# Ternary weights' preparation one beat earlier, and unread matmuls in two of TensorE's waits

**Trace summary.** The page is one execution under the profiler, slowest core; times in us unless marked ns, Lnnn a source line. Parts: engine busy times, 40 slices in busy tenths (PEclk is TensorE's granted clock), DMA queues, the critical chain, the costliest instruction groups (busy, mean ns, idle before and its releaser), DMA issues.

```text
span 1277.4 us, 22263 instructions
## 1 busy us (share of the span) xinstructions
PE 1192.4 (93%) x6218; PEld 570.5 (45%) x6218; DVE 1148.5 (90%) x3129; ACT 1110.7 (87%) x1840; POOL 1111.1 (87%) x1249
## 2 busy tenths in 40 slices
PE   1888999999999999999999999999999999999963
PEld 1434444444444444444444444444444444444421
DVE  5566999999999999999999999999999999999886
ACT  4847999999999989999898999989999999899864
POOL 5677999998999999999999999999999999998862
PEclk9989999999999999999999999999999999999985
DMA  8344778887887788788887888898787788887543
GB/s 259 82 91 75 142 157 165 155 152 157 160 166 156 155 158 168 150 161 157 162 150 159 157 164 154 162 158 155 157 164 158 157 157 164 154 158 140 108 99 91
DMA packets 399020, 191.39 MB, mean 150 GB/s; under 512 B 347056, under 2 KB 347184, under 8 KB 398896
## 3 DMA queue, kind: packets, MB, share of 16 engines
q1 hardware_dynamic: 381488, 156.41, 58.5%
q0 software_dynamic: 17408, 33.56, 16.4%
HBM read 38.90 MB, written 33.55 MB: 57 GB/s over the span
## 4 chain that ended last, share of the span: by engine, by line
DVE 35%; POOL 29%; PE 15%; issue 12%; DMA 4%; ACT 3%; POOLq 0%; DVEq 0%; SPq 0%; ACTq 0%
POOL dx L834 5%; PE UU L530 5%; POOL rs L804 4%; PE YY L547 4%; PE AL L530 4%; POOL dx L841 3%; DVE FF L400 3%; POOL rs_y L849 3%; DVE st_f L417 3%; DVE YY L388 3%; DVE st_y L395 3%; DVE xt L454 3%; DVE z L380 3%; POOL WC_raw L830 3%; POOL w L823 3%
## 5 line engine op out<-in xcount | busy, mean ns | idle before, releaser
L530 PE MATMUL UU<-nT,WBT 128*128 128x512 f16 x1512 | 351.8, 383 | 9.8 <-DMA nT<-n 5.6
L547 PE MATMUL YY<-WCT,hT 128*128 128x512 f16 x1536 | 355.3, 381 | 0.0
L530 PE MATMUL AL<-nT,WaT 128*128 128x512 f16 x1536 | 352.4, 379 | 0.0
L530 PEld LDWEIGHTS UU<-nT,WBT 128*128 128x128 f16 x1512 | 148.7, 99 | 192.0 <-DVE hf L371 9.6
L530 PEld LDWEIGHTS AL<-nT,WaT 128*128 128x128 f16 x1536 | 150.3, 98 | 181.3
L804 POOL TENSOR_TENSOR rs<-ve,pw 128x4 f32<-128x4 f32 x142 | 169.5, 1194 | 57.2 <-DVE ve L447 50.4
L547 PEld LDWEIGHTS YY<-WCT,hT 128*128 128x128 f16 x1536 | 145.8, 98 | 153.6 <-issue 3.4
L845 POOL TENSOR_TENSOR hT<-hf,hT 128x512 f16<-128x512 f32 x128 | 179.1, 1399 | 12.0 <-ACT hT L710 12.0
L812 POOL TENSOR_TENSOR n<-n 128x512 f16<-128x512 f32 x128 | 173.9, 1359 | 13.1 <-ACT n L734 10.3
L834 POOL TENSOR_TENSOR dx<-dx,Dbc 128x512 f32<-128x512 f32 x128 | 162.4, 1269 | 1.8 <-ACT dx L746 1.8
L371 DVE TENSOR_TENSOR_SCAN hf<-al,hf,UU 128x512 f32<-128x512 f32 x120 | 152.5, 1271 | 0.1
(11 more groups left out here) (136 smaller groups left out, 2245.7 us busy)
## 6 DMA issues: line engine op xcount, KB each, us to landing
xt<-in_L_attn_x_dram SPq DMA_DIRECT2D x128, 256.0 KB, 3.3
dx<-bCb POOLq DMA_DIRECT2D x64, 512.0 KB, 5.6
out_dram<-ob SPq DMA_DIRECT2D x128, 256.0 KB, 3.3
nT<-n SPq DMA_TRANSPOSE x128, 3.1
zT<-z SPq DMA_TRANSPOSE x128, 3.4
qT<-q SPq DMA_TRANSPOSE x128, 4.1
hf<-in_L_attn_W_B_w_dram SPq DMA_DIRECT2D x4, 256.0 KB, 5.8
hf<-in_L_attn_W_alpha_w_dram SPq DMA_DIRECT2D x4, 256.0 KB, 6.3
```

The source lines that it names most:

```text
L530: last = nc.tensor.matmul(bk[:, :], WT[:, wh, c, (a % G) * P:(a % G + 1) * P], nT[:, i_par, nh, c, :], start=p == 0 and c == 0, stop=p == ...
L547: last = nc.tensor.matmul(YY[n % 2][:, :], hT[:, par, hh, c, i * P:(i + 1) * P], WCT[:, wh, c, :], start=c == 0 and hh == 0 and wh == 0, s ...
```

**Timings so far.**

- median of 3 runs: 1284.16 us
- profiled execution: 1279.2 us, span 1277.4 us
- mean granted TensorE clock: 0.982 of full speed
- busy share PE, DVE, ACT, POOL: 93%, 90%, 87%, 87%
- chain that ended last, by engine: DVE 35%, POOL 29%, PE 15%, issue 12%
- granted clock, 50 to 55, 65 to 70, 85 to 90 us: 0.67, 0.69, 0.74
- granted clock, 90 to 95 us: 0.92
- granted clock, 100 to 1200 us: 1.00 in each stretch read
- TensorE busy, 110 to 120 us: 6.44 of 10 us
- TensorE busy, 200 to 1100 us: 891.31 of 900 us

**Task.**

```
x  = L0_attn_x                                  # 2 x 8192 x 512, f32
xn = layernorm(layernorm(x)) * ln_w + ln_b
a  = sigmoid(xn @ W_alpha.T + b_alpha);  u = xn @ W_B.T + b_B
h[t] = a[t] * h[t-1] + u[t]                     # along 8192 positions
y  = h @ W_C.T + b_C + D * layernorm(x)
x  = x + layernorm(y)
z  = layernorm(x) @ Hadamard(512)
q  = 4-bit quantization of z, row by row
wq = tern(W) * scale;  scale = mean |W| of a row;  tern = +1, 0, -1 at a threshold of scale/2
x  = x + layernorm(q @ wq.T)
```

**Change tried.** The ternary weights' steps move from beats 9 to 13 to beats 8 to 12 on VectorE, TensorE and ScalarE. In beats 6 and 8 TensorE gets 9 and 22 matmuls of 128x128 by 128x512 f16 into bank FF1, whose results nobody reads; they read WBT, which is complete by then. In beat 6 they stand ahead of the matmul that `wc_scale` waits for.

```diff
# VectorE
                 elif s == 8:
                     wc_low()
-                elif s == 9:
                     tern_scales()
                     tern(0)
-                elif s == 10:
+                elif s == 9:
                     tern(1)
                     tern(2)
-                elif s == 11:
+                elif s == 10:
                     tern(3)
# TensorE
+            def idle_work(count):
+                pe.wait_ge(w_hi, 3 * C)
+                for _ in range(count):
+                    nc.tensor.matmul(FF1[:, :], WBT[:, 0, 0, 0:P], WBT[:, 0, 0, :], start=True, stop=True)
...
                 elif s == 6:
+                    idle_work(9)
                     common_top()
+                elif s == 8:
+                    idle_work(22)
+                elif s == 10:
+                    turns_of(3 * C, 3 * C + 2)
                 elif s == 11:
-                    turns_of(3 * C, 3 * C + 2)
+                    turns_of(3 * C + 2, 4 * C)
                 elif s == 12:
-                    turns_of(3 * C + 2, 4 * C)
-                elif s == 13:
                     row_turn()
# ScalarE
+                elif s == 9:
+                    diagonal()
                 elif s == 10:
-                    diagonal()
+                    tern_out(0, 2)
                 elif s == 11:
-                    tern_out(0, 2)
+                    tern_out(2, C)
                 elif s == 12:
-                    tern_out(2, C)
-                elif s == 13:
                     row_out()
```

**After the run.** The edit hardly moved the run time (-0.48%).

| | before | changed |
|---|---|---|
| median | 1280.67 us (6 runs) | 1275.04 us (6 runs) |
| lowest to highest | 1278.22 to 1285.81 | 1273.69 to 1278.2 |
| profiled execution, span | 1279.2, 1277.4 us | 1274.1, 1272.3 us |
| mean granted clock | 0.982 | 0.979 |

The ratio is 0.9952, 95% interval 0.9931 to 0.9973. The changed kernel is faster by 5.6 us of the medians; timed again on another occasion it had a ratio of 0.9933 (0.9915 to 0.9951). Of the 18 runs of the kernel before that stand beside the last two experiments, two were in a slow state (1443.94 and 3274.44 us) and are left out of the ratios and medians given there.

The account below looks back on a forecast made before the run. It took the first 125 of 1277 us, where the pipeline fills and engines wait for one another, as the place to save. Savings of 7.1 us less 1.5 us gave 5.6 us net, hence 1278.5 us, range 1271 to 1286.

Parts of the forecast that it names:

- The warm clock: TensorE's U projection sets after the 2.14 and 5.60 us waits: unread matmuls keep the clock at 2.4 GHz, saving 1.7 and 1.5 us.
- The third wait: TensorE's 2.70 us wait for VectorE's scan behind two ternary columns: moving one a beat earlier shrinks it by 1.5 us.
- its slow set: The 12 matmuls behind that 2.70 us wait, 4.45 us against 2.75 warm: the slowness goes with the wait, saving 1.7 us.
- The row's wait: Beat 14, TensorE: the 0.69 us wait for the ternary scales' row goes.
- The 1.5 us taken off: Deduction from 7.1 us for VectorE's scales beside the low part in beat 8 and ScalarE's wait for turns in beat 10.
- The feared slower outcome: Beats 8 and 10: added work makes 3 us TensorE waits, each with a 1.7 us slow set; 1288 us; slower chance 0.08.
- A microsecond saved early is one off the end: First 125 us: each microsecond saved there comes off the end, since the beats after it follow in order.

Follow-up runs that it names:

- the last two experiments: Scales' row alone back in beat 13 of the changed kernel, ratio 0.994; scales' row alone moved to beat 12 in the kernel before, ratio 0.9963.

**Why the sum was right and its terms were not.**

In what follows, a beat is one round of the pipeline, a set is the 12 matmuls of one projection (2.75 us when warm), and the row is the ternary scales' row, which TensorE turns (`row_turn`) and ScalarE copies out (`row_out`). The unread matmuls are the nine of beat 6 and the 22 of beat 8. The shift is the rest of the change, the ternary steps a beat earlier.

**The main cause.** Before, ScalarE waits for turns of TensorE at the end of beat 12 (the last ternary columns) and again at the end of beat 13 (the row). The change leaves only one of these two beats with such a wait, beat 12, and that is most of its gain. With only the row moved into beat 12 of the kernel before, so that beat 13 is free, the kernel took 1277.0 us against 1281.46, ratio 0.9963 (0.995 to 0.9975). The whole change gave 0.9952 (0.9931 to 0.9973). With the row of the changed kernel back in beat 13, so that beat 12 is the free one, the ratio was 0.994 (0.9916 to 0.9965). So it seems to count that one of the two beats is free; which one makes no difference that was measured. The other kernels fall in line. Where both beats kept the wait, the ratio was 1.0001 (only the unread matmuls added) and 0.9986 (only VectorE's steps moved); in every kernel with one of them free it was 0.9971 or lower. The whole change with both beats held again was not built.

The traces suggest what each costs. At the end of beat 13, before, ScalarE idles 4.52 us until the row is turned. Then z, VectorE's low part of it and the rest of beat 14 are late, and TensorE pays later, in waits for the transposed q:

```profile
120.44 0.60 ACT L662 ACTIVATE swbc<-FF 128x512 f32<-128x512 f32 x1 [4.52 <-PE FF L492]
...
121.55 0.71 ACT L702 ACTIVATE z<-WC_raw,rs 128x512 f16<-128x512 f32 x1
```
```profile
140.01 1.02 PE L559 MATMUL FF<-ternT,qT 128*128 128x512 f16 x4 [0.51 <-DMA qT<-q]
...
149.08 1.03 PE L559 MATMUL FF<-ternT,qT 128*128 128x512 f16 x4
...
159.10 1.02 PE L559 MATMUL FF<-ternT,qT 128*128 128x512 f16 x4 [0.77 <-DMA qT<-q]
```

These are ScalarE's and TensorE's timelines of the kernel before. The lengths of the first four beats from the first ternary product, as differences of such starts, were 9.10, 9.82, 9.07 and 10.02 us before, and 9.08, 9.08, 9.08 and 9.11 in the changed kernel. Over six beats that is 1.65 us. To it come 0.72 us at the row itself (from its turn to the matmul behind it, 121.09 - 119.35 = 1.74 us before, 102.79 - 101.77 = 1.02 after). The length of ScalarE's idle time is not the price: in the changed kernel with the row back in beat 13 it was 2.64 us, and the same two long beats followed (9.81 and 10.03 us). In the changed kernel itself it was 2.77 us, a beat earlier, and none followed:

```profile
112.27 0.60 ACT L672 ACTIVATE swbc<-FF 128x512 f32<-128x512 f32 x1 [2.64 <-PE FF L491]
```
```profile
102.86 0.60 ACT L672 ACTIVATE swbc<-FF 128x512 f32<-128x512 f32 x1 [2.77 <-PE FF L491]
```

The first of these lines is of the kernel with the row back, the second of the changed kernel.

At the end of beat 12 the price is another: z comes late, its transpose takes 6.0 us to land instead of 3.0, and TensorE waits 3.5 us ahead of the Hadamard product of beat 13. That wait stood in both kernels (3.56 and 3.46 us) and was gone in the one whose beat 12 was free, where the transposes of z landed in 3.0 us; a wait of 0.80 us came in its place. The traces offer a reason, not tested: GpSimd's 512 KB transfer of dx. In the kernel before, in the changed one and in the five other kernels that kept this wait at 3.5 us it was issued 0.7 to 0.8 us ahead of that transpose of z, which took 6.0 us each time. Where it was issued 2.2 us ahead (only the row moved) the transpose took 4.6 us and TensorE waited 2.12 us, and where it was issued 2.0 us behind (beat 12 free) the transpose took 3.0 us. The chain of waits of the changed kernel has the piece (start us, length us, what):

```profile
102.86 0.04 ACT swbc L672
...
104.04 0.65 ACT z L713
...
104.71 0.70 DVE z L379
...
105.43 6.02 DMA zT<-z
...
111.59 0.61 PE XH L593 x8
```

**The warm clock, 3.2 us for the unread matmuls: failed as a term of its own.** The forecast took each slow set behind a wait for a loss that unread matmuls would save. The lengths were right within 0.2 us: nine took 2.11 and 22 took 4.91 us, and in the changed kernel the sets of beats 7 and 9 were warm. With the unread matmuls alone put into the kernel before, the time stayed (ratio 1.0001, 0.9986 to 1.0016). The step that failed is that a slow set seen in one execution is one that all executions pay for. The set of beat 7 was slow in the profile of the kernel before, and was warm in the profiles of all four other kernels that had no unread matmuls ahead of it (one of them behind the same wait, 2.15 us), so the 1.7 us were mostly not the nine's to save. Beat 9 is another matter. In four profiles with nothing in its wait (5.6 to 7.0 us) the set took 4.26 to 5.28 us. With the 22 it was warm in the four profiles where 0.91 to 1.89 us of the wait were left ahead of it, and took 4.26 and 4.45 us in the two where 2.22 us were left. On top of the shift the unread matmuls probably do count: the shift alone had 0.9971 (0.9959 to 0.9983), the whole change 0.9952 (0.9931 to 0.9973) and, timed again, 0.9933 (0.9915 to 0.9951). These were timed on three occasions and not side by side, and the whole change without the nine had 0.9967 (0.9953 to 0.998), so this is not settled. A likely reason that they showed nothing alone is in that kernel's profile: it was 1.9 us ahead at beat 11, then a set of beat 13 was slow that was warm before (3.71 us), and the third ternary product came behind a wait of 2.26 us, with another slow set after it (3.55 us). This was read from one execution, the longest of its kernel, and not tested.

**The third wait, 1.5 us, and its slow set, 1.7 us: the wait right in mechanism, the sum small in effect.** This is the wait ahead of beat 11, which VectorE's ternary columns were said to cause. With VectorE's steps alone a beat earlier the wait fell from 2.70 to 0.69 us and the set took 2.76 us. But the kernel gained only 1.2 us (ratio 0.9986, 0.9973 to 0.9998). In that profile sets of beats 5 and 13 were slow that were warm before (4.36 and 3.77 us), and ScalarE's waits at the end of beats 12 and 13 stayed. The slow set of beat 11 was no sure loss either: with only the row moved, the same wait of 2.69 us was followed by a warm set (2.76 us).

**The row's wait, 0.69 us: the term that was mis-sized.** The forecast took for the row's step the wait of TensorE ahead of the first ternary product. Moving the row alone was worth 4.5 us of the medians (0.25 to 0.5% by the interval): it also took away ScalarE's wait at the end of beat 13 and the long beats that came two and four beats later.

**The 1.5 us taken off for VectorE's added work in beat 8 and ScalarE's wait in beat 10: half right.** VectorE's work in beat 8 did make a new wait of 1.89 us ahead of beat 9, which starts 0.52 us later than before; with the scales and the first column back in beat 9 the wait moved to beat 10 (1.81 us), and the ratio was 0.9965 (0.9952 to 0.9979). ScalarE's wait in beat 10 (2.25 us) cost nothing that shows on TensorE: the turns of 0.88 us stand where 0.69 us of the third wait were left. The feared slower outcome, two new waits with slow sets, did not come.

**A microsecond saved early is one off the end: roughly.** Of the lead of 8.12 us at the seventh ternary product 5.10 us were left at the last one in the profiled pair; with only the row moved, 3.50 of 4.40 us.

So the net gain forecast, 5.6 us, is the 5.6 us that the medians show (1280.67 to 1275.04), by errors that cancelled, which is luck: the unread matmuls and the third wait too high, the row far too low. The forecast time of 1278.5 is above the measured 1275.04 because it started from 1284.16, the median of three runs, where six gave 1280.67.

Open: how the 5.6 us divide between the row and the warm sets. With the row alone moved, the way from the U projection's set of beat 11 to the seventh ternary product took 85.50 us against 90.11 before, of which 1.70 is a slow set that this execution did not have. So the trace accounts for 2.9 us of the 4.5 that the medians show (3.2 to 6.4 by the interval, as 0.25% and 0.5% of 1282). The parts measured do not add: the row alone 0.9963, the whole shift, which holds it, 0.9971, with intervals that overlap.

**What to carry to other kernels.**

A step at the end of a beat can cost more than the wait at its one reader: look at which engine waits for it, at what that engine does next, and at the length of the next five beats. Here it paid to put two steps of this kind into one beat rather than two. Before counting a slow set as a saving, see whether a second execution has it.

**What the hardware showed.**

- After a wait of TensorE of about the same length, the set behind it took 2.75 us in one execution and over 4 in another: ahead of beat 5 (waits of 1.14 to 1.45 us, with one of about 9 us shortly before) it took 2.75 us in four of the ten profiles and 4.24 to 4.87 in the other six. The granted clock of the changed kernel was 0.50 of full speed, the level of 1.2 GHz, from 25 to 35 us, and 1.00 there in the kernel before. It was 1.00 there too in the profile of the kernel with the unread matmuls alone, whose set took 4.87 us, so the length of the set is the safer reading. The Trainium skill ("TensorE: Matmul & The Clock Gate", in "Part 1: The HAM clock gate") says that the number of matmuls at the slow rate differs from run to run of one kernel, by the phase of the monitor that sets the clock as the kernel starts. The traces agree as far as they go: the ten profiles, whose code is the same up to this place, had either length there.
- Unread matmuls ran at the rate of the sets, 4.91 us for 22, and the granted clock was 1.00 from 50 to 95 us in the changed kernel. In the two kernels where 2.22 us of the wait were left behind the 22 it was 0.81 and 0.69 from 65 to 70 us.
- The same transpose of z landed in 3.0, 4.6 or 6.0 us. It took 6.0 us in all seven kernels where GpSimd's 512 KB transfer of dx had been issued 0.7 to 0.8 us before it.
